# Landmark stage of an early-fusion embedding kernel: new order of work on all engines, roots by ScalarE, scores on row groups

### What is the reference?

```python
emb = word_e + seg_e + posi_e + modal_e + delay_e + age_e + npi_e   # four gathers, two sines
h = (emb - mu) * rsqrt(var + 1e-12) * gamma + beta                  # first layer norm
h = concat([patches(x) @ W.T + b, h])                               # 16 image rows before 512 text rows
x = layernorm(h, eps=1e-5)                                          # second layer norm
q, k, v = split(x @ w_qkv.T)                                        # 12 heads of 16
q_landmarks, k_landmarks = means over groups of 9 rows              # 64 each
attn2 = softmax(q_landmarks @ k_landmarks.T)                        # sim2
attn3 = softmax(q_landmarks @ k.T)                                  # sim3
u = attn3 @ v
```

### What does the change do?

The order of the turn changes on every engine. TensorE makes sim2 and the first two pairs' scores before q0 and the values, and takes scores for two pairs at a time, each matmul on the 32 rows that hold its two heads (before: all 128 rows, with the other heads' rows masked to zero). The image rows' values share a bank with q0b. The eleven-step reciprocal root on VectorE becomes a logarithm and an exponential on ScalarE followed by one Newton step on VectorE. VectorE, instead of GpSimd, adds the gathered pairs of rows; the next sample's embedding opens the turn on VectorE, and the moments of the one after it are taken within the turn. ScalarE normalises the next sample after the second exponential, and computes sines at the turn's end, between two loads of function tables. The program of TensorE is the same loop of 16 turns; ScalarE's loop now begins with turn 0.

```diff
 LM_PRODUCTS = [("hnT0", "A0"), ("hnT1", "A1"), ("hnT2", "A2"), ("hnT3", "A3"),
-               ("k2a", "A0"), ("k2b", "A1"), ("land", "A2"), ("q1a", "A3"), ("q1b", "A0"), ("q0a", "A1"), ("q0b", "A2"),
-               ("v01", "A0"), ("v23", "A1"), ("v4", "A2"), ("sim2", "A3")]
-for _p in range(PAIRS):
-    LM_PRODUCTS += [(f"sim3_{_p}", f"S{_p % 2}"), (f"p3T_{_p}", "A1" if _p % 2 else "A3"), (f"p3I_{_p}", "A2")]
-    if _p in LM_ATTN2:
-        LM_PRODUCTS.append((LM_ATTN2[_p], "A0"))
-LM_PRODUCTS += [("u", "A0"), ("uT", "A1")]
-LM_DVE = 63
+               ("k2a", "A0"), ("k2b", "A1"), ("land", "A2"), ("q1a", "A3"), ("q1b", "A0"), ("sim2", "A1"),
+               ("sim3_0", "S0"), ("sim3_1", "S1"), ("q0a", "A2"), ("q0b", "A3"), ("v01", "A0"),
+               ("sim3_2", "S0"), ("sim3_3", "S1"), ("p3T_0", "A1"), ("p3I_0", "A2"), ("p3T_1", "A3"), ("p3I_1", "A2"), ("v23", "A0"),
+               ("sim3_4", "S0"), ("sim3_5", "S1"), ("xT", "A0"),
+               ("p3T_2", "A1"), ("p3I_2", "A2"), ("p3T_3", "A3"), ("p3I_3", "A2"), ("x", "A0"),
+               ("p3T_4", "A1"), ("p3I_4", "A2"), ("p3T_5", "A3"), ("p3I_5", "A2"), ("u", "A0"), ("uT", "A1")]
+LM_DVE = 45
+EPS = (1e-12, 1e-5)
...
             def sum_rows(b):
-                gp.wait_ge(c.gathered, b * (16 * 4 * TT) + 16 * 4 * TT)
-                nc.gpsimd.tensor_tensor(c.got[:, :, 0:2, :], c.got[:, :, 0:2, :], c.got[:, :, 2:4, :], ALU.add).then_inc(paired, 1)
                 gp.wait_ge(paired, b + 1)
-                gp.wait_ge(embedded, ONE + b)
                 nc.gpsimd.tensor_tensor(emb[:], c.got[:, :, 0, :], c.got[:, :, 1, :], ALU.add).then_inc(halfway, 1)
                 gp.wait_ge(sined, b + 1)
...
+                def scores(r):
+                    if r == 0:
+                        S.wait_free(te, "k2b", b)
+                    if r == 2:
+                        S.wait_free(te, "q1b", b)
+                    te.wait_ge(exp3, ONE + b * PAIRS + 2 * r)
+                    src = k2 if r < 2 else k1
+                    for c0, n in ((0, 512), (512, NP - 512)):
+                        for p in (2 * r, 2 * r + 1):
+                            r0 = 32 * (p % 4) + (64 if r == 2 else 0)
+                            last = nc.tensor.matmul(ps[:, bank(f"sim3_{p}") + c0 // 512, 0:n], ql[r0:r0 + 32, 2 * p:2 * p + 2, :],
+                                                    src[r0:r0 + 32, c0:c0 + n], start=True, stop=True)
+                            if c0:
+                                last.then_inc(S.full(f"sim3_{p}"), 1)
...
                 rows("q1a", 128, 0, HALF)
                 rows("q1b", 128, HALF, HALF)
-                rows("q0a", 0, PAD, N // 2)
-                rows("q0b", 0, PAD + N // 2, N // 2)
-                for k in range(TT + 1):
-                    product = ("v01", "v23", "v4")[k // 2]
-                    rows_n, c0 = (P, PAD + NI + P * k) if k < TT else (NI, PAD)
-                    if k % 2 == 0:
-                        S.claim(te, product, b)
-                    for e in range(2):
-                        last = nc.tensor.matmul(ps[0:rows_n, bank(product), H * (k % 2):H * (k % 2) + H],
-                                                hnT[:, e, c0:c0 + rows_n], c.wT[:, e, 448:640],
-                                                start=(e == 0), stop=(e == 1))
-                    if k % 2 or k == TT:
-                        last.then_inc(S.full(product), 1)
...
...
                 S.claim(te, "sim2", b)
@@ -702,59 +740,29 @@
                     last = nc.tensor.matmul(ps[:, bank("sim2"), M * p:M * p + M], ql[:, 2 * p:2 * p + 2, :],
                                             land[:, 3 if p < 4 else 1, :], start=True, stop=True)
                 last.then_inc(S.full("sim2"), 1)
-                def scores(p):
-                    product = f"sim3_{p}"
-                    if p == 0:
-                        S.wait_free(te, "k2b", b)
-                    if p == 4:
...
-                    te.wait_ge(exp3, ONE + b * PAIRS + max(p - 1, 0))
-                    src = k2 if p < 4 else k1
-                    nc.tensor.matmul(ps[:, bank(product), 0:512], ql[:, 2 * p:2 * p + 2, :], src[:, 0:512], start=True, stop=True)
-                    nc.tensor.matmul(ps[:, bank(product) + 1, 0:NP - 512], ql[:, 2 * p:2 * p + 2, :], src[:, 512:NP],
-                                     start=True, stop=True).then_inc(S.full(product), 1)
...
                 scores(0)
+                rows("q0a", 0, PAD, N // 2)
+                rows("q0b", 0, PAD + N // 2, N // 2, signal=False)
+                values("q0b", TT, N // 2).then_inc(S.full("q0b"), 1)
+                S.claim(te, "v01", b)
+                values("v01", 0, 0)
+                values("v01", 1, H).then_inc(S.full("v01"), 1)
                 scores(1)
-                for p in range(PAIRS):
-                    if p + 2 < PAIRS:
-                        scores(p + 2)
-                    if p == 4:
-                        S.claim(te, "x", b)
-                    if p == 5:
-                        te.wait_ge(half_squared, b + 1)
-                    turn_probs(p)
-                    if p == 1:
-                        attn2_turned()
-                    if p >= 4:
-                        attn2_squared(p - 4)
+                turn_probs(0)
+                turn_probs(1)
+                S.claim(te, "v23", b)
+                values("v23", 2, 0)
+                values("v23", 3, H).then_inc(S.full("v23"), 1)
+                scores(2)
+                attn2_turned()
+                turn_probs(2)
+                S.claim(te, "x", b)
+                turn_probs(3)
+                attn2_squared(0)
+                turn_probs(4)
+                te.wait_ge(half_squared, b + 1)
+                turn_probs(5)
+                attn2_squared(1)
...
+            def roots(w, b):
+                sc.wait_ge(varied[w], b + 1)
+                nc.scalar.activation(lnv[:, w, :], mv[:, w, :, 1], ACT.Ln, bias=eps[:, w:w + 1]).then_inc(logged[w], 1)
+                sc.wait_ge(logged[w], b + 1)
+                nc.scalar.activation(rstd[:, w, :], lnv[:, w, :], ACT.Exp, scale=-0.5).then_inc(rooted[w], 1)
...
-            def turn(b, following, second, third, first=False):
-                sc.wait_ge(S.full("v4"), ONE + b * S.uses["A2"])
+            def tables():
+                nc.scalar.preload_act_table_set("natural_log_exp_and_others")
+            def turn(b, following, second, third):
+                sc.wait_ge(S.full("q0b"), ONE + b * S.uses["A3"])
                 copy(hnT[:, :, PAD:PAD + NI], c.hnT_img[:, :, bass.ds(b * NI, NI)]).then_inc(img_in, 1)
...
                         copy(q0[:, 1, 0:HALF - PAD], ps[:, bank(part), PAD:HALF]).then_inc(S.free(part), 1)
                     else:
                         copy(q0[:, 1, HALF - PAD:N], ps[:, bank(part), 0:HALF]).then_inc(S.free(part), 1)
-                for part, half in (("q0a", 0), ("q0b", 1)):
-                    S.wait_full(sc, part, b)
-                    copy(q0[:, 0, N // 2 * half:N // 2 * half + N // 2], ps[:, bank(part), 0:N // 2]).then_inc(S.free(part), 1)
-                if first:
-                    rounds(b + 2)
-                if second:
-                    sines(b + 2)
-                for k, part in enumerate(("v01", "v23", "v4")):
-                    S.wait_full(sc, part, b)
-                    if k < 2:
-                        copy(v[:, 2 * k:2 * k + 2, :], ps[:, bank(part), 0:2 * H].rearrange("p (k h) -> p k h", k=2)).then_inc(S.free(part), 1)
-                    else:
-                        copy(v[0:NI, TT, :], ps[0:NI, bank(part), 0:H]).then_inc(S.free(part), 1)
+                if following:
+                    roots(1, b + 1)
                 sc.wait_ge(sub2, b + 1)
                 nc.scalar.activation(w2[:], w2[:], ACT.Exp).then_inc(exp2, 1)
-                for p in range(PAIRS + 1):
-                    if p < PAIRS:
-                        sc.wait_ge(max3, b * PAIRS + (p + 1))
-                        if p >= 3:
-                            S.wait_full(sc, f"p3I_{p - 3}", b)
-                        src = ps[:, bank(f"sim3_{p}"):bank(f"sim3_{p}") + 2, :].rearrange("p k n -> p (k n)")[:, 0:NP]
-                        nc.scalar.activation(p3[:, p % 3, :], src, ACT.Exp, bias=small[:, 3, p:p + 1],
-                                             accum_out=small[:, 4, p:p + 1]).then_inc(exp3, 1)
-                    if p:
-                        q = p - 1
-                        S.wait_full(sc, f"p3I_{q}", b)
-                        copy(p3T[0:NI, TT, q, :], ps[0:NI, bank(f"p3I_{q}"), 0:HW]).then_inc(S.free(f"p3I_{q}"), 1)
-                        if q == 1:
-                            S.wait_full(sc, "xT", b)
-                            copy(x2T[:], ps[:, bank("xT"), 0:3 * HW].rearrange("p (k m) -> p k m", k=3)).then_inc(S.free("xT"), 1)
-                        if q == 5:
-                            squares(b)
+                def exps(p):
+                    sc.wait_ge(max3, b * PAIRS + (p + 1))
```

(182 more changed lines are left out.)

145 lines of the change are left out of this document (70 added, 75 removed).

### Where does the old version spend its time?

One profiled execution on the slowest core, in us unless ns is written; L12 is line 12 of the kernel. 1 busy time (PEld: TensorE's weight loads), 2 busy tenths in 40 slices (PEclk: granted clock), 3 DMA queues, 4 the chain that ended last, 5 costly groups with the idle time before them and its releaser, 6 DMA issues. The chain is left out here.

```text
span 2068.6 us, 37419 instructions
## 1 busy us (share of the span) xinstructions
PE 1467.3 (71%) x12920; PEld 996.2 (48%) x12920; DVE 1033.5 (50%) x3088; ACT 763.6 (37%) x1546; POOL 525.4 (25%) x559
## 2 busy tenths in 40 slices
PE   5166665666777666699799979889888864544358
PEld 2144444444555444466699935455545532222135
DVE  2854545554554454564666656667777730000015
ACT  1133233334343333444355445665666630000000
POOL 3375344445343344410211021011011000000003
PEclk9566677677676666778899979999999976667655
DMA  4021111111110111100000040000000019999933
GB/s 95 14 62 41 34 45 45 45 45 45 35 39 27 43 34 45 45 14 29 18 19 18 19 124 15 25 26 24 16 26 26 13 31 279 279 279 259 217 98 139
DMA packets 47340, 141.15 MB, mean 68 GB/s; under 512 B 9045, under 2 KB 20922, under 8 KB 47162
## 3 DMA queue, kind: packets, MB, share of 16 engines
q1 hardware_dynamic: 31506, 108.29, 19.4%
q0 software_dynamic: 14592, 31.67, 5.9%
q10 hardware_dynamic: 1176, 0.25, 0.1%
HBM read 118.89 MB, written 21.28 MB: 68 GB/s over the span
## 5 line engine op out<-in xcount | busy, mean ns | idle before, releaser
L723 PE MATMUL psum<-const,lm_p 128*128 128x128 f32 x384 | 76.0, 332 | 169.2 <-ACT lm_p3T L783 90.7
L1850 PE MATMUL psum<-ex_w,ex_xg 96*32 96x256 f32 (+3 forms) x512 | 83.3, 826 | 137.9 <-DMA ex_w<-in_L_ffn_b 133.9
L670 PE MATMUL psum<-lm_hnT,late_room 96*128 96x288 f32 (+1 forms) x384 | 156.3, 582 | 8.9 <-ACT lm_hnT L783 8.9
L723 PEld LDWEIGHTS psum<-const,lm_p 128*128 128x128 f32 x384 | 53.5, 176 | 180.2 <-ACT lm_p3T L783 101.9
L1889 DVE COPY ex_hT<-psum 128x768 f32<-128x768 f32 x16 | 15.3, 958 | 234.6 <-PE psum L1861 234.6
L713 PE MATMUL psum<-lm_k,lm_ql 128*128 128x512 f32 x192 | 108.2, 646 | 31.3 <-ACT lm_p L861 23.9
L670 PEld LDWEIGHTS psum<-lm_hnT,late_room 96*128 96x128 f32 x384 | 105.3, 284 | 47.7 <-ACT lm_hnT L783 14.8
L968 DVE TENSOR_REDUCE lm_small<-psum 128x1 f32<-128x576 f32 x96 | 72.4, 754 | 109.7 <-remote 106.7
L1850 PEld LDWEIGHTS psum<-ex_w,ex_xg 96*32 96x32 f32 (+1 forms) x512 | 23.0, 165 | 194.2 <-DMA ex_w<-in_L_ffn_b 109.6
L1882 ACT ACTIVATE ex_hs<-psum 128x768 f32<-128x768 f32 x16 | 13.0, 811 | 258.5 <-PE psum L1850 258.5
L783 ACT ACTIVATE lm_p3T<-psum 16x128 f32<-16x128 f32 x96 | 25.2, 262 | 219.1 <-remote 149.6
(11 more groups left out here) (287 smaller groups left out, 3604.0 us busy)
## 6 DMA issues: line engine op xcount, KB each, us to landing
ex_w<-in_L_ffn_w SPq DMA_DIRECT2D x32, 2304.0 KB, 22.9
q_rows<-lm_q SPq DMA_DIRECT2D x16, 528.0 KB, 2.7
at_qb<-q_rows SPq DMA_DIRECT2D x16, 528.0 KB, 3.5
out<-h POOLq DMA_DIRECT2D x16, 384.0 KB, 2.9
attn_rows<-lm_x SPq DMA_DIRECT2D x16, 192.0 KB
pi_x_in<-attn_rows SPq DMA_DIRECT2D x16, 192.0 KB, 2.8
router_rows<-at_CT SPq DMA_DIRECT2D x16, 132.0 KB, 2.3
co_CT<-router_rows SPq DMA_DIRECT2D x16, 132.0 KB, 2.5
```

The costliest lines, as they stand in the source:

```text
L670: last = nc.tensor.matmul(ps[:, bank(product), 0:width], c.wT[:, e, lo:lo + P], hnT[:, e, c0:c0 + width], start=(e == 0), stop=(e == 1))
L723: last = nc.tensor.transpose(ps[:, bank(f"p3T_{p}"), HW * k:HW * k + HW], p3[:, p % 3, c0:c0 + P], c.ident)
L1850: last = nc.tensor.matmul(hid[u][R32 * j:R32 * j + R32, c0:c0 + n], xg[0:rows, u, k, j, :], w1[u][0:rows, j, k, c0:c0 + n], start=(k == 0) ...
```

### What were the times without the change?

| | us |
| --- | --- |
| median of 3 runs (lowest, highest) | 2084.69 (2070.14, 2103.02) |
| profiled execution, its own time | 2070.28 |
| its span in the trace | 2068.6 |
| TensorE busy in the span | 1467.3 |
| VectorE busy | 1033.5 |
| ScalarE busy | 763.6 |
| GpSimd busy | 525.4 |

### What happened to the run time?

The kernel now needs 2.2% more time.

The changed kernel takes 2119.92 us (median of 10 runs, 2102.34 to 2158.59) against 2091.49 us for the kernel before (median of 10 runs). The ratio is 1.0222, with a 95% interval of 1.0148 to 1.0297: slower by about 2%. The profiled execution took 2126.01 us, with a span of 2124.3 us. (Ratios leave disturbed executions out, medians do not, so the two differ a little.)

A forecast was written before the change was run, and what follows sets the result against it. Landmark turns were taken as set by gathers, or close to TensorE-bound without them; 13 x 4 + 2 x 5 = 62 us off 2084.7 gave about 2022 us, 8 in 10 between 1935 and 2080.

The forecast's parts named there:

- The 62 us of savings: Landmark stage, sixteen turns: 13 turns with gathers at 4 us saved plus 2 without at 5 us, 62 us.
- If two pairs run side by side, half of the scores' time goes.: TensorE scores, 6.8 us a turn: two pairs on separate row groups side by side save half, 3.4 us.
- The term of 5 us saved in an undisturbed turn: Turn without gathers: halved scores, filled TensorE idling, and mostly hidden table loads and small VectorE steps save 5 us.
- The 108.2 us that the forecast took for the scores: TensorE scores in the landmark stage of the kernel before: 108.2 us over 96 pairs, 6.8 us a turn.
- First scores come before q0 and the values, so TensorE has work while the softmax goes round: TensorE in each turn: of 4 us idle during the softmax on VectorE and ScalarE, perhaps 1.5 us gets filled.
- the waits among the gathers: Turns with gathers: about 19 us longer than those without, from indirect transfers; the change was taken to leave this in.
- the 4 us saved around them: Turns with gathers: the last transfer's end sets much of the turn, so 4 us saved instead of 5.
- A little lost in the longer prologue: Before the first turn: a small loss set against the 62 us of savings, given no size of its own.
- The named way to be slower: Landmark turns: deferred q0 and values fall among gathers, longer dependence costs 2 us a turn net, 2115 us; slower overall 0.09.

The follow-up runs named there:

- the second trace: The changed kernel itself run and profiled once more, nothing altered, beside the kernel before; 2134.29 us, ratio 1.023 (1.0046 to 1.0415).
- the first trace: The first profile of the changed kernel against the kernel before; profiled execution 2126.01 us, median 2119.92 us, ratio 1.0222.

### Why was the prediction wrong?

The forecast was 2022 us, faster by 3%; the kernel came out at 2119.9 us, slower by 2.2% as the ratio has it, outside the range that ended at 2080. The step that failed is one that the forecast took without a reason: that the matmuls keep their speed when the order and the rows of the scores change. The 62 us of savings were priced with durations of the kernel before; the landmark stage ended 62.7 to 82.7 us later instead.

The largest single cause that the runs show is TensorE's granted clock in the landmark stage. In turns with gathers it was 0.67 to 0.79 before, and in the changed kernel it is 0.50 to 0.59 in one trace and 0.50 to 0.68 in another, so that TensorE spends most of each turn at 1.2 GHz and not at 2.4. Two parts of the change lower it. The first is the score matmuls on 32 rows: put alone into the kernel before, in the old order, they took the clock from 0.774 to 0.729 over the span, made the kernel slower by 2.85% (1.57% to 4.13%), and let the landmark stage end 37.5 us later. Taken out of the changed kernel alone, they brought the end of the stage 43.8 and 23.8 us forward (against its two traces). The second is the new order: with the q0 products back behind q1 the clock over the span rose from at most 0.715 to at least 0.734. Computing q1 twice in place, more work and no product moved, brought it to at least 0.750 and the end of the stage 44.8 and 24.8 us forward.

The clock is not the whole loss. With q0 put back and the scores on 128 rows at once, the stage still ended 43.1 us later than before, where the changed kernel's two traces have 82.7 and 62.7 us. Of these 43.1 us, 19.1 are there when the second turn opens, and 26.8 come in the twelve turns with gathers; the last two turns and the tail (from the opening of the last turn to the end of the stage) give 2.8 back. Nor did the whole kernel's time follow: with the scores on 128 rows alone its ratio to the kernel before was 1.0306 (1.0189 to 1.0424), no lower than the changed kernel's 1.0222, though its stage ended earlier.

What it is in the 32-row scores that lowers the clock is open as well. In the kernel before with that one edit, the clock is at 1.00 going into the scores; TensorE then waits 1.73 to 1.80 us for an exponential, where it waited 0.80 to 0.87 us with scores on 128 rows, and in each of fifteen turns the clock falls less than 2 us after this wait ends. In the last turn but one it then stays at 0.50 through 12 us in which TensorE is busy throughout. Fewer rows at work and the longer wait were not tried apart.

Step by step:

- "If two pairs run side by side, half of the scores' time goes." Right at equal clock: 1.29 us for two pairs against 2.3 us. What failed is what the forecast assumed behind it, that the other matmuls and the scores themselves keep their clock. At the low level two pairs cost 2.40 us. The term of 5 us saved in an undisturbed turn measured 10.5 us lost, and 8.8 us in the second trace: the two turns without gathers take 99.5 and 96.0 us together instead of 78.4. (The 108.2 us that the forecast took for the scores leave out the products of the last 64 columns, another 32.3 us in the kernel before; this changes nothing in the account.)
- "First scores come before q0 and the values, so TensorE has work while the softmax goes round", 1.5 us a turn of its idle time filled. It was not: TensorE idles 8.4 us in the last two turns together, against 8.6 us before. It is busy 91.2 us of 99.5 because the same matmuls take longer. With the clock restored, by scores on 128 rows and q0 put back, the two turns took 77.6 us, 0.8 us less than before; but that variant takes back a part of the order too, so what the order is worth at the high level is not shown.
- The forecast left the waits among the gathers in. They did stay, as waits without a releaser of 11.3 us on VectorE and 8.9 us on ScalarE in one turn. What was wrong is the 4 us saved around them. Turns with gathers take 61.8 and 60.3 us in two traces against 57.6; with scores on 128 rows and q0 put back, at a clock of 0.61 to 0.73, still 59.8. So a part of the 2.7 to 4.2 us lost in each, up to 2.2 us, may be waits of the changed kernel and not the clock. How large it is, and which wait, stays open.
- "A little lost in the longer prologue" was put at nothing in the sum. It measured 17 to 18 us by the opening of the second turn. The first turn opens at 139.2 us instead of 109.9, because a turn now opens with the next sample's embedding, and the second sample's must be summed before the loop. VectorE stands for those gathers ahead of the first turn, in this row of the changed kernel's timeline:

```profile
113.78 1.76 DVE L954 TENSOR_TENSOR got<-got 128x1536 f32<-128x1536 f32 x1 [14.48 <-DMA got<-modal_seg_table,idx_b]
```

  Part of the delay comes back in a shorter first turn; the second opens at 205.0 us against 187.9, and at 205.8 us in the second trace. No variant of the changed kernel moved this: all of them open the second turn between 204.8 and 207.0 us.
- The named way to be slower, 2115 us because q0 and the values, deferred, fall into the time of the gathers, came within 5 us of the measured time. Its mechanism is not what the runs show. With the scores on 128 rows, turns with gathers took 59.0 us with q0 deferred and 59.8 us with q0 put back, so the deferral itself cost nothing there. Putting q0 back in the changed kernel shortened these turns from 61.8 and 60.3 us to 58.3, but the clock rose along with it: six of the twelve turns stand at 0.65 or above, and in the two traces of the changed kernel one of twenty-four does. That the named time came near is luck.

In the first trace the end of the landmark stage sums so: 17.1 us by the second turn, 50.0 us in twelve turns with gathers (12 x 4.2), 21.1 us in the last two, and 5.5 us given back in the tail, 82.7 us later in all. The second trace has 17.9, 32.9, 17.6 and 5.7, 62.7 us. The totals differ by less than that: the stage beyond, above all the experts, is not the same from one execution to the next.

The sign of it stood in the trace of before: turns with gathers at a clock of 0.67 took 59 to 60 us and those at 0.77 and 0.79 took 54.3 and 52.3 us. A forecast that priced matmuls by a duration from those rows took one level of the clock for granted, and the change touched what TensorE does just where the clock came up.

The Trainium skill, in "TensorE: Matmul & The Clock Gate", Part 1, says that the low clock is the default and that a monitor of how busy TensorE has been releases it. The two levels agree with the traces here, 0.50 and 1.00. That the clock fell behind a wait of 1.80 us fits such a rule. Read as the busy time of the profile it does not carry further: in the kernel before with 32-row scores the clock stood at 0.50 with TensorE busy 12.00 us of 12.00, and in the kernel before at 1.00 with 8.31 of 10, with scores that read 128. The measurement decides: the profile's busy share does not tell the level.

### What carries over to other kernels?

Before splitting matmuls over row groups, or cutting their rows down to what is needed, look at the granted clock of the stretch: an edit that halves one product can go with a lower clock and slow all others. Try such an edit alone first; here it alone cost 2.85%, which the reordering around it hid. But undo it too before calling it the whole cause: without it the changed kernel's landmark stage still ended 38.9 us later than before. Price a term of TensorE at both levels of the clock, and when busy time rises though the work is the same, read it as a lower clock and not as better use. Compare a variant with a run of the old kernel made beside it: the old kernel's own median here went from 2068 to 2091 us.

### What did the runs show that was not expected?

- Work added made the stage shorter: with q1 computed twice the span's granted clock was 0.750 instead of 0.695 and 0.707, the twelve turns with gathers took 59.0 us instead of 61.8 and 60.3, and the stage ended at 1046.9 us instead of 1091.7 and 1071.7. For the whole kernel the gain is not settled.
- Being busy does not by itself bring the high level back soon: in the changed kernel the clock stood at 0.50 from 948 to 972 us, while TensorE was busy for all of it.
- The expert stage, with the same instructions in all kernels, took 278.2, 280.2, 303.4, 305.0, 307.9, 309.5, 318.3 and 338.8 us in the eight profiles. A change worth 2% is as large as this spread, so the end of the stage that a change touches is a better measure than the total of a few runs.
